# Second cross-attention tile stage: probability scaling on GpSimd a turn later, output normalised first in the turn, residual kept in a ring of four

### What is the reference?

```python
x = x + L0_xattn(layernorm(x), ctx_512)      # 4 x 512 rows of 256
x = x + L0_ffn(layernorm(x))                 # 16 experts, top 4, plus one shared expert
x = x + L1_xattn(layernorm(x), ctx_512)      # 16 heads, 64 context rows, below
x = x + L1_ffn(layernorm(x))                 # 8 experts, top 2

def L1_xattn(q, kv):
    scores = einsum('bhnd,bhmd->bhnm', heads(q @ Wq), heads(kv @ Wk)) * 64 ** -0.5
    attn = softmax(scores, axis=-1)
    return merge(einsum('bhnm,bhmd->bhnd', attn, heads(kv @ Wv))) @ Wo + bo
```

### Which lines change?

In the stage of the second cross-attention:

- GpSimd scales the probabilities of tile j-3 in turn j, ahead of the second pair of gathers, and waits for VectorE's normalisation of tile j-1 first. Before, it scaled tile j-2 as the last thing of turn j.
- VectorE's turn begins with the normalisation of the output (x_xn) of tile j-5; before, it stood after the first of four combining operations. The order after the combining is now maximum, normalised input (cn), difference, residual addition with its statistics, sum; before, it was maximum, difference, cn, sum, logits, residual addition with its statistics.
- `cnorm.x` has four slots, and the residual addition reads it directly. GpSimd's addition of the output bias to each tile (L1228) is gone.
- In the expert stage of the first MoE, ScalarE computes a sixteenth of the bias, and GpSimd adds it to the 32 blocks of B1, one behind each of the first 32 gathers. Each head's probabilities sum to one, so the 16 heads bring the whole bias through the output product.

```diff
--- before.py
+++ after.py
@@ -881,16 +881,16 @@
 class TileNorm:
 
 
-    def __init__(self, nc, g, sb, sem, name):
+    def __init__(self, nc, g, sb, sem, name, held=2):
         self.nc, self.g = nc, g
-        self.x = sb(name + "_x", [P, 2, C])
+        self.x = sb(name + "_x", [P, held, C])
         self.st6, self.mv = sb(name + "_st6", [P, 2, 6]), sb(name + "_mv", [P, 2, 2])
         self.ve, self.rstd = sb(name + "_ve", [P, 2, 1]), sb(name + "_rstd", [P, 2, 1])
         self.s_halves, self.s_mv, self.s_ve, self.s_rstd = (sem(f"{name}_{n}") for n in ("halves", "mean_var", "var_eps", "rstd"))
 
-    def vector(self, dve, t, k, s_x):
+    def vector(self, dve, t, k, s_x, at=None):
         dve.wait_ge(s_x, t + 1)
-        self.nc.vector.bn_stats(self.st6[:, k, :], self.x[:, k, :]).then_inc(self.s_halves, 1)
+        self.nc.vector.bn_stats(self.st6[:, k, :], self.x[:, k if at is None else at, :]).then_inc(self.s_halves, 1)
         dve.wait_ge(self.g.s_eps, 1)
         dve.wait_ge(self.s_halves, t + 1)
         self.nc.vector.bn_aggr(self.mv[:, k, :], self.st6[:, k, :]).then_inc(self.s_mv, 1)
@@ -923,8 +923,8 @@
         .then_inc(s_nrm, 1)
 
 
-def normalise(nc, norm, dst, k):
-    return nc.vector.tensor_scalar(dst[:, k, :], norm.x[:, k, :], norm.mv[:, k, 0:1], norm.rstd[:, k, :], ALU.subtract, ALU.mult)
+def normalise(nc, norm, dst, k, at=None):
+    return nc.vector.tensor_scalar(dst[:, k, :], norm.x[:, k if at is None else at, :], norm.mv[:, k, 0:1], norm.rstd[:, k, :], ALU.subtract, ALU.mult)
 
 
 def stage_tiles0(nc, g, wr):
@@ -1157,7 +1157,7 @@
 
 
 
-    W, E, K, R = H * S, MOE1.experts, MOE0.top, 2
+    W, E, K, R, HELD = H * S, MOE1.experts, MOE0.top, 2, 4
     sorted_y = g.sorted_y[MOE0.name]
     with ExitStack() as st:
         def sb(name, shape, dt=FP32):
@@ -1175,11 +1175,11 @@
         eT = sb("eT", [P, 2, PAIRS, P])
         cn, xn = sb("cn", [P, 2, C]), sb("xn", [P, 2, C])
         xT = sb("xT", [P, 2, CC, P])
-        cnorm, norm = TileNorm(nc, g, sb, sem, "cnorm"), TileNorm(nc, g, sb, sem, "norm")
+        cnorm, norm = TileNorm(nc, g, sb, sem, "cnorm", HELD), TileNorm(nc, g, sb, sem, "norm")
         c_ps, sc, tr, o_ps, x_ps, l_ps = ps("c"), ps("sc", W), [ps(f"tr{j}") for j in range(2)], ps("o"), ps("x"), ps("l")
         s_dsum, s_acc, s_x0, s_cn, s_ct, s_ce = (sem(n) for n in ("dense_added", "acc", "x0", "cn", "c_transposed", "cT"))
-        s_sc, s_mx, s_sub, s_ex, s_den, s_rd, s_nrm, s_tr, s_ev, s_o, s_bias, s_x = (sem(n) for n in (
-            "scores", "max", "shifted", "exp", "den", "rden", "probs", "transposed", "eT", "out", "bias_added", "added"))
+        s_sc, s_mx, s_sub, s_ex, s_den, s_rd, s_nrm, s_tr, s_ev, s_o, s_x = (sem(n) for n in (
+            "scores", "max", "shifted", "exp", "den", "rden", "probs", "transposed", "eT", "out", "added"))
         s_xn, s_xt, s_xe, s_lg, s_lo = (sem(n) for n in ("xn", "x_transposed", "xT", "logits", "logits_out"))
         s_kept, s_stored = [sem(f"kept{k}") for k in range(2)], [sem(f"stored{k}") for k in range(2)]
         s_got, s_dense = [sem(f"got{k}") for k in range(R)], [sem(f"dense{k}") for k in range(R)]
@@ -1224,9 +1224,12 @@
                     t = j - 1
                     if 0 <= t < NT:
                         cnorm.pool(pool, t, t % 2)
-                        pool.wait_ge(s_x0, t + 1)
-                        nc.gpsimd.tensor_tensor(g.X[:, t, :], cnorm.x[:, t % 2, :], g.bias_rows[:, 3 * C:4 * C], ALU.add)\
-                            .then_inc(s_bias, 1)
+                    t = j - 3
+                    if 0 <= t < NT:
+                        pool.wait_ge(s_rd, t + 1)
+                        if t + 2 < NT:
+                            pool.wait_ge(s_cn, t + 3)
+                        softmax_scale(nc, ex, rden, s_nrm, t % 2)
                     t = j
                     if t < NT:
                         gather(t, K // 2, K)
@@ -1235,10 +1238,6 @@
                     t = j - 4
                     if 0 <= t < NT:
                         norm.pool(pool, t, t % 2)
-                    t = j - 2
-                    if 0 <= t < NT:
-                        pool.wait_ge(s_rd, t + 1)
-                        softmax_scale(nc, ex, rden, s_nrm, t % 2)
 
             @block.tensor
             def _(pe):
@@ -1333,48 +1332,53 @@
             def _(dve):
                 def turn(items):
                     _, comb, new, _, pv, lg = items
+                    if lg:
+                        t, r, _ = lg
+                        dve.wait_ge(norm.s_rstd, t + 1)
+                        if after(t, 2):
+                            dve.wait_ge(s_xt, t - 1)
+                            dve.wait_ge(s_stored[r % 2], (t - r % 2) * 8)
+                        normalise(nc, norm, xn, r % 2).then_inc(s_xn, 1)
                     if comb:
                         t, r, _ = comb
                         n = Count(t * (K - 1))
                         dve.wait_ge(s_dsum, t + 1)
                         dve.wait_ge(s_got[r % R], (t - r % R) * (16 * K // R) + 16 * K)
                         for e in range(K):
-                            if e == 1 and lg:
-                                t5, r5, _ = lg
-                                dve.wait_ge(norm.s_rstd, t5 + 1)
-                                if after(t5, 2):
-                                    dve.wait_ge(s_xt, t5 - 1)
-                                    dve.wait_ge(s_stored[r5 % 2], (t5 - r5 % 2) * 8)
-                                normalise(nc, norm, xn, r5 % 2).then_inc(s_xn, 1)
                             if e > 0:
                                 dve.wait_ge(s_acc, n.n)
-                            if e == K - 1 and after(t, 2):
-                                dve.wait_ge(s_bias, t - 1)
-                            dst = g.X[:, t, :] if e < K - 1 else cnorm.x[:, r % 2, :]
+                            dst = g.X[:, t, :] if e < K - 1 else cnorm.x[:, r % HELD, :]
                             last = nc.vector.scalar_tensor_tensor(dst, got[:, r % R, e, :], g.WK[:, t, e:e + 1], g.X[:, t, :],
                                                                   ALU.mult, ALU.add)
                             if e < K - 1:
                                 last.then_inc(s_acc, n.up())
                         last.then_inc(s_x0, 1)
-                        cnorm.vector(dve, t, r % 2, s_x0)
-                    elif lg:
-                        t, r, _ = lg
-                        dve.wait_ge(norm.s_rstd, t + 1)
-                        dve.wait_ge(s_xt, t - 1)
-                        dve.wait_ge(s_stored[r % 2], (t - r % 2) * 8)
-                        normalise(nc, norm, xn, r % 2).then_inc(s_xn, 1)
+                        cnorm.vector(dve, t, r % 2, s_x0, r % HELD)
                     if new:
                         t, r, _ = new
+                        s3 = sc[:, :].rearrange("p (h s) -> p h s", h=H)
                         dve.wait_ge(s_sc, t + 1)
-                        if after(t, 2):
-                            dve.wait_ge(s_tr, 2 * t - 2)
-                        softmax_max(nc, dve, sc, mx, ex, s_mx, s_sub, t, r % 2)
+                        nc.vector.tensor_reduce(mx[:, r % 2, :], s3, AX.X, ALU.max).then_inc(s_mx, 1)
                     if comb:
                         t, r, _ = comb
                         dve.wait_ge(cnorm.s_rstd, t + 1)
                         if after(t, 2):
                             dve.wait_ge(s_ct, t - 1)
-                        normalise(nc, cnorm, cn, r % 2).then_inc(s_cn, 1)
+                        normalise(nc, cnorm, cn, r % 2, r % HELD).then_inc(s_cn, 1)
+                    if new:
+                        t, r, _ = new
+                        if after(t, 2):
+                            dve.wait_ge(s_tr, 2 * t - 2)
+                        dve.wait_ge(s_mx, t + 1)
+                        nc.vector.tensor_tensor(ex[:, r % 2, :, :], s3, mx[:, r % 2, :].unsqueeze(2).broadcast_to([P, H, S]),
+                                                ALU.subtract).then_inc(s_sub, 1)
+                    if pv:
+                        t, r, b = pv
+                        dve.wait_ge(s_o, t + 1)
+                        if after(t, 2):
+                            dve.wait_ge(s_kept[r % 2], (t - r % 2) * 8)
+                        nc.vector.tensor_tensor(norm.x[:, r % 2, :], cnorm.x[:, r % HELD, :], o_ps[:, :C], ALU.add).then_inc(s_x, 1)
+                        norm.vector(dve, t, r % 2, s_x)
                     if new:
                         t, r, _ = new
                         dve.wait_ge(s_ex, t + 1)
@@ -1383,14 +1387,6 @@
                         t, r, _ = lg
                         dve.wait_ge(s_lg, t + 1)
                         nc.vector.tensor_copy(g.LG[:, t, :E], l_ps[:, :E]).then_inc(s_lo, 1)
-                    if pv:
-                        t, r, _ = pv
-                        dve.wait_ge(s_o, t + 1)
-                        dve.wait_ge(s_bias, t + 1)
-                        if after(t, 2):
```

(11 more changed lines are left out.)

### What did one profiled run look like?

One profiled execution on the slowest core, in us unless ns is written; L12 is line 12 of the kernel. 1 busy time (PEld: TensorE's weight loads), 2 busy tenths in 40 slices (PEclk: granted clock), 3 DMA queues, 4 the chain that ended last, 5 costly groups with the idle time before them and its releaser, 6 DMA issues. The chain is left out here.

```text
span 1230.9 us, 17022 instructions
## 1 busy us (share of the span) xinstructions
PE 967.5 (79%) x4852; PEld 614.2 (50%) x4853; DVE 584.9 (48%) x1393; ACT 432.5 (35%) x979; POOL 566.4 (46%) x703
## 2 busy tenths in 40 slices
PE   2466888878589969589999956788884399999994
PEld 2223333433367756366666633555553156666662
DVE  5343455554477748822222226888783522322221
ACT  2123455556145447434444421221220122222221
POOL 0414444433145530504444437777741546566552
PEclk9768999989699988679999988999997599999998
DMA  4326133330100012024545444322213513322333
GB/s 154 96 71 215 53 80 87 85 82 3 38 10 23 18 55 109 17 83 131 134 129 130 131 136 135 109 86 79 72 43 128 195 31 48 49 43 44 50 40 89
DMA packets 61224, 101.84 MB, mean 83 GB/s; under 512 B 12176, under 2 KB 50000, under 8 KB 60496
## 3 DMA queue, kind: packets, MB, share of 16 engines
q1 hardware_dynamic: 45152, 71.23, 18.1%
q0 software_dynamic: 15872, 29.54, 12.2%
q10 hardware_dynamic: 144, 0.38, 0.1%
HBM read 70.44 MB, written 32.57 MB: 84 GB/s over the span
## 5 line engine op out<-in xcount | busy, mean ns | idle before, releaser
L1961 DVE COPY el_hT<-el_h 128x128 f32<-128x128 f32 (+1 forms) x136 | 55.7, 410 | 310.6 <-PE el_h L1911 310.6
L1786 POOL DMA_INDIRECT el_xg<-rows_l,FROM x120 | 115.2, 960 | 126.5 <-PE el_x L1893 112.8
L1880 PE MATMUL el_gu<-gate_up_sb_l,el_xT 128*128 x320 | 146.4, 601 | 1.8 <-ACT el_xT L1933 1.8
L1927 ACT ACTIVATE el_sil<-el_gu 128x128 f32<-128x128 f32 (+1 forms) x136 | 50.5, 371 | 229.3 <-PE el_gu L1880 229.3
L580 ACT ACTIVATE sa_pT<-sa_ps_unit 128x512 f32<-128x512 f32 (+1 forms) x176 | 91.8, 559 | 109.9 <-PE sa_ps_unit L463 109.7
L1880 PE MATMUL el_gu<-shared_weights,el_xT 128*128 x384 | 110.9, 412 | 11.1 <-issue 7.5
L331 POOL TENSOR_SCALAR_AFFINE_SELECT sa_pT<-sa_pT 128x256 f32<-128x256 f32 (+1 forms) x96 | 45.5, 482 | 133.4 <-ACT sa_pT L580 133.4
L638 DVE CUSTOM_DVE_ANT_0 sa_masked<-sa_ps_s,sa_mask 128x384 bf16<-128x384 f32 (+1 forms) x128 | 75.1, 620 | 39.8 <-PE sa_ps_s L448 39.8
L463 PE MATMUL sa_ps_unit<-sa_stack 99*128 99x512 bf16 (+3 forms) x256 | 64.5, 309 | 37.2 <-DMA sa_stack<-sa_mrow 36.9
L1880 PEld LDWEIGHTS el_gu<-shared_weights,el_xT 128*128 128x128 f32 x384 | 66.6, 193 | 49.1 <-issue 43.8
L1880 PEld LDWEIGHTS el_gu<-gate_up_sb_l,el_xT 128*128 128x128 f32 x320 | 58.5, 193 | 61.3 <-issue 61.3
(11 more groups left out here) (235 smaller groups left out, 1923.1 us busy)
## 6 DMA issues: line engine op xcount, KB each, us to landing
sorted_y_l<-el_yg SPq DMA_DIRECT2D x96, 128.0 KB, 2.5
split_keys<-sa_parts SPq DMA_DIRECT2D x16, 384.0 KB, 2.5
sa_stack<-split_keys SPq DMA_DIRECT2D x32, 192.0 KB
shared_weights<-gate_up_l SPq DMA_DIRECT2D x1, 4352.0 KB, 13.9
sa_stack<-split_keys SPq DMA_DIRECT2D x32, 128.0 KB
rows_l<-x_xn SPq DMA_DIRECT2D x32, 128.0 KB, 1.7
shared_weights<-down_l SPq DMA_DIRECT2D x8, 512.0 KB, 3.9
down_sb_l<-down_l SPq DMA_DIRECT2D x1, 2176.0 KB, 8.6
```

Of the source, the lines that this page charges most:

```text
L1786: nc.gpsimd.indirect_dma_start(xg[:, t % R, :], None, g.rows[m.name], bass.IndirectOffsetOnAxis(ap=g.FROM[:, t - first:t - first + 1], axi ...
L1880: last = nc.tensor.matmul(gu_ps[r % 2][:, n:n + w], xT[:, r % 2, c, :], gate_up[:, e_mid, c, n:n + w], start=c == 0, stop=c == CC - 1)
```

### What were the times without the change?

| what | value |
|---|---|
| median of 3 runs | 1230.13 us (1226.92 to 1235.45) |
| the profiled execution's own time | 1232.65 us |
| span of the profile | 1230.9 us |
| busy PE / VectorE / ScalarE / GpSimd | 967.5 / 584.9 / 432.5 / 566.4 us |
| granted TensorE clock, mean | 0.907 |
| gather issue on GpSimd (L1215), mean | 1023 ns, 4 a turn |
| shared expert's rows added on GpSimd (L1234), mean | 736 ns |
| reciprocal deviation of the output on GpSimd (L900, L902), mean | 195 + 605 ns |
| softmax scaling on GpSimd (L922), both layers, mean | 1900 ns |
| combining on VectorE (L1354), mean | 509 and 491 ns, 4 a turn |
| statistics on VectorE (L893, L896), mean | 428 + 182 ns |
| maximum, difference, sum on VectorE (L909, L911, L916), mean | 1222, 1224, 1220 ns |
| normalised output on VectorE (L927 x_xn), both layers, mean | 1093 ns; shortest 403, longest 1992 |
| products of this stage on PE (L1272, L1288) | 61.1 + 66.3 us of 16 tiles |

### What happened to the run time?

New time over old: 0.987, so faster.

The kernel after takes 1216.39 us (median of 4 runs, 1212.40 to 1216.53), the kernel before 1230.39 us beside it (4 runs). The medians lie 14.0 us apart. The ratio of all the runs, not of the medians, is 0.987, 95% interval 0.984 to 0.990, a gain of 1.0 to 1.6%. The forecast was 1226 us with 1217 as its lower end.

What follows compares the result with a forecast made beforehand. The prediction took a loop of waits between VectorE and GpSimd to set the turn, GpSimd's order making it 11.3 us after; 0.3 to 0.4 us less in some 12 turns, 4 us in all, gave 1226 us, range 1217 to 1234.

Steps and rivals of the forecast that it cites:

- What the change removes: VectorE's turn beside the scaling: a loss of about 1.6 us goes; GpSimd also loses the 0.72 us bias addition.
- The pace is set by a loop of waits between VectorE and GpSimd: Between about 740 and 910 us: no engine is full, TensorE busy 28.6 us of 35, VectorE 28.8, GpSimd 26.9.
- The contention beside the scaling goes, and most of it becomes a wait: VectorE's turn: ready near 6 us, it waits for GpSimd until 8.2, so most of its 1.6 us becomes a wait.
- The sum for the new turn, 11.3 us: GpSimd's order to the output's reciprocal deviation at 8.2 us, then xn 0.4, combining 2.1, statistics 0.5, with handovers 11.3 us.
- A gain of 0.3 to 0.4 us in some 12 turns: Turns of 11.35 us on the mean, later ones nearer 11.8, get shorter by this much, 4 us in all.
- Nothing counted for the drain: End of the pipeline, behind the last cn: the prediction has no term for it.
- Gathers issued nearer to the combining: A tile's last two gathers, behind the scaling: landing 1.5 us later than counted gives 1244 us; slower by over 1%, chance 0.07.
- The bias additions in the expert stage cost nothing: Expert stage: 32 additions to B1, some 23 us on GpSimd, cost nothing as TensorE sets the pace, gathers four tiles ahead.

### Why the prediction fell short: the order of the residual addition made the gain, and the scaling's move cost time

**The main cause of the measured 14 us.** The kernel after makes the residual addition and its statistics ahead of the softmax sum; before, they stood at the end of VectorE's turn, and GpSimd, which needs them for the output's reciprocal deviation and then scales the probabilities, waited 1.04 to 1.93 us a turn for them. That one move, made alone in the kernel before, brought it to 1210.7 us, 20.8 us faster (ratio 0.982, interval 0.979 to 0.984), with turns of 10.50 us for 11.82. The scaling started 5.8 us behind the aggregate of the input statistics and not 7.6. Two things share in this that no run separates: GpSimd has the statistics earlier, and the residual addition fills time in which VectorE waited for ScalarE's exponentials (0.57 us in the turn read). Some 0.3 us of a turn may also be the clock's, granted at 1.00 in the stage there for 0.94 before; at 1.00 in both, the turns took 10.27 to 10.58 us for 11.41 to 11.54. The move of the scaling, in contrast, made the kernel before slower when made alone (1245.4 us, ratio 1.009), and the kernel after ran in 1205.3 us with it undone.

**How the parts add up.** Each figure is against the kernel before, timed beside it. The residual addition's place alone made the kernel 20.8 us faster. With all of VectorE's new order it was 16.8 us faster; the output normalised first, made alone, cost 4.5 us. With the bias addition gone as well (and with the four slots and the additions to B1 that belong to that) it was 27.1 us faster, and with the scaling's move, which completes the change, 14.0 us. So the measured result is two gains, of about 21 and 10 us, less two losses, of about 4 and 13 us.

**What the change removes.** This is the step that failed in the mechanism. The prediction took off VectorE's stall beside the scaling and the bias addition, and put GpSimd's wait for the output's statistics at nothing without a reason. VectorE's new order takes that wait away. With this order alone, and the stall and the bias addition both kept, the kernel took 1215.6 us, the whole gain.

**The pace is set by a loop of waits between VectorE and GpSimd.** Right. In windows of 35 us no engine was full, before or after, and in the kernel after VectorE stands idle for 2.28 us in the turn read until GpSimd has the output's reciprocal deviation.

**The contention beside the scaling goes, and most of it becomes a wait.** Right as it stands, but this is not where the gain comes from. VectorE's normalisation of the output, x_xn, took 1.99 us before and 0.47 us after, while 2.28 us of waiting came in ahead of it. The Trainium skill, "SBUF — State Buffer", section "SBUF: two separate sides", says that VectorE and GpSimd share one pair of ports, and that for some of VectorE's operations one instruction holds it to its end while the other is blocked; by that rule the trace agrees, as x_xn ended within 0.2 us of the scaling's end. With the scaling put back to the end of the turn, x_xn was held to 2.13 us and ended 7.51 us behind the aggregate; in the kernel after it was not held and ended at 8.15 us. That difference, 0.64 us, is nearly all of the difference between the two turns (11.02 and 10.36 us). Moved ahead of the gathers, the scaling (1.90 us) and its wait for the normalised input (0.66 us) delay all that GpSimd does up to the deviation, for which VectorE waits.

**The sum for the new turn, 11.3 us.** The forecast built the new turn up piece by piece and came 0.3 us too high. The ten steady turns took 11.01 us on the mean. The prediction had the normalised input, cn, end 1.8 us behind the aggregate, the scaling at 3.9, the gathers at 6.4 and the output's deviation at 8.2; in the trace they end at 1.61, 3.65, 6.09 and 7.64. VectorE's part behind that took 3.38 us, where the prediction had 3.1. Two errors of opposite sign leave 0.3 us a turn.

**A gain of 0.3 to 0.4 us in some 12 turns.** This failed by its size. The prediction named two lengths for the old turn, 11.35 us on the mean and nearly 11.8 in the later turns, and its gain lies between what the two give with 11.3 us. The mean includes the first three turns of 9.6 to 10.1 us, in which the pipeline fills. The ten turns that count took 11.82 us. The prediction's own 11.8 and 11.3 gave 0.5 us a turn; the trace gave 0.81, or 8.1 us in ten turns, against the 4 us forecast for all.

**Nothing counted for the drain.** The stretch behind the last cn got shorter by 4.0 us (32.9 to 28.9). In the kernel before, x_xn is held for 1.98 us in two of these turns also, and TensorE waits for it. In the kernel after, the output's statistics are early there as well, and x_xn starts 0.14 us ahead of the scaling and takes 0.40 us. With VectorE's new order alone the stretch took 28.8 us, so the order makes this difference too.

**Gathers issued nearer to the combining.** This was the way in which the kernel could have become slower. It doesn't show in the steady turns of the kernel after, where the trace has no wait of VectorE for gathered rows: its wait for GpSimd's deviation and x_xn cover the landing. It does show with the scaling moved alone, where VectorE waits 2.94 us in a turn for the gathered rows: there no early statistics of the output, and no earlier cn, make up for it.

**The bias additions in the expert stage cost nothing.** Right. From the index list of the expert stage to the first cn there were 213.1 us before (526.6 to 739.7) and 212.4 after (525.1 to 737.5), with 23.5 us more work on GpSimd. What the removal of the bias addition is worth, the prediction left within its sum. With it put back the kernel after takes 1223.95 us, some 7.6 us more, of which 3.9 us lie in the ten steady turns: there cn takes 0.75 us for 0.41 beside it, and the scaling starts 0.35 us later. With the scaling in its old place the removal was worth 10.3 us.

### What carries over to other kernels?

Where two engines pass work to each other in a loop, walk the loop from one instruction round to itself and look for the waits that end with something the other engine does late for no reason; here the order of two independent pieces on VectorE was worth 1.8% of the kernel. A stall by contention can't be priced by its length alone: taking it away by moving the blocking instruction puts that instruction in front of other work, and here that cost more than the stall of 1.6 us a turn gave back. Take the length of a turn from the steady turns, add the drain, and judge each part of a change by itself, since here two parts gained 21 and 10 us and two others lost 4 and 13.

### What did the runs show of the hardware?

Not only x_xn, which reads one tensor, is held beside a GpSimd operation on SBUF. The combining, which reads two tensors in SBUF, took 1.50 to 1.83 us for 0.48 beside the scaling in ten turns of the kernel with the residual addition moved alone, and cn took 0.75 us for 0.41 beside the bias addition. In the kernel after the difference and the residual addition, which read PSUM, kept their 1.22 and 0.41 us beside the scaling. With the scaling moved alone it ran beside the sum, which reads one tensor in SBUF and kept its 1.22 us. The Trainium skill's page "SBUF — State Buffer", section "SBUF: two separate sides", names operations with two inputs in SBUF among those that take the shared ports; by that rule the combining's 1.65 us agrees.

Who starts first matters only with some distance. With 0.14 us ahead of the scaling, x_xn took 0.40 us and the scaling 2.01 for 1.90; with 0.07 to 0.08 us ahead, in the kernel after with the scaling put back, x_xn took 2.13 us, so the earlier recorded start did not keep it from being held. Where between the two the border lies, and whether the recorded start is that of the access to the ports, stays open.
